# Another order of the stages of a turn in a two-layer transformer kernel on one core

### Which function is being tuned?

```python
h = tokens(x)                                      # 14 x 14 patch sums @ channel weights
h = concat([h, txt], axis=1)
h = h + L0_attn(layernorm(h))                      # 12 heads of 16; q, k, v, probabilities, output rounded
h = h + L0_ffn(layernorm(h))                       # routed: 41 tokens by attention, the others by a mix; then gelu MLP 768
h = h + L1_attn(layernorm(h))                      # 12 heads of 16, softmax
h = h + L1_ffn(layernorm(h))                       # one shared and three routed experts of 384, two by top-k
return h                                           # (32, 273, 192) float32
```

### What does the change do?

The list `TURN` is replaced by another order of the same stages; nothing else is touched. On TensorE, n2f moves behind qk0.1, and v1 to ahead of ey.1 and mx.0; gate comes after four mx; the mx stand in runs of two to five; a0.2 goes ahead of the runs of mx behind dy.0, a0.3 ahead of c1, a0.5 ahead of fd; s1.0 and s1.1 follow one another; pv.0 comes ahead of them; pv.1 moves between a2.6 and a2.7; mg moves behind ob.1; n3f behind ey.8; pr0 goes ahead of dy.3, and rtr follows dy.3. On VectorE, cw moves ahead of n0s, n0n behind n2n; on GpSimd n1s ahead of n0n. The pool stages, with their loads on SP, move as the list shows.

```diff
--- before.py
+++ after.py
@@ -49,13 +49,13 @@
 TURN = """
-tok n4s n4n n0s n0n n4f n1s n2n qk1.0 qk1.1 n2f cw v2 n0f qk0.0 qk0.1 ey.0 ez.0 ey.1 mx.0 mx.1 v1 mx.2 ez.1 gate mx.3
-n1n mx.4 k1 mx.5 v0 mx.6 a0.0 mx.7 pool.0 cl.0 cl.1 ey.2 ez.2 mx.8 mx.9 rta a0.1 dy.0 pk0 mx.10 r1 pk1 mx.11 mx.12
-ey.3 mx.13 mx.14 vs ez.3 s1.0 mx.15 gt cl.2 mx.16 cl.3 a0.2 pool.1 mx.17 mx.18 mx.19 mx.20 mx.21 s1.1 ey.4 mx.22 ey.5
-ez.4 mx.23 pv.0 mx.24 mx.25 ez.5 t1.0 cl.4 og.0 t1.1 mx.26 mx.27 rtb mx.28 mx.29 c1 mx.30 cl.5 a0.3 mx.31 mx.32 mx.33
-mx.34 mx.35 ct cl.6 mt dy.1 a2.0 a2.1 a2.2 a2.3 wo a2.4 a2.5 pw.0 os.0 a2.6 a2.7 ob.0 a2.8 a2.9 pw.1 a2.10 pool.2 cl.7
-os.1 mg pool.3 a2.11 pool.4 ob.1 ey.6 n3s ey.7 ez.6 pw.2 os.2 ey.8 n3n n3f ez.7 ez.8 a0.4 dy.2 f0.0 pv.1 ob.2 og.1
-cl.8 cl.9 f0.1 f0.2 pr1 ey.9 ez.9 fd a0.5 pool.5 cl.10 ey.10 cl.11 ey.11 n5s ez.10 n5n pv.2 og.2 ez.11 n5f dy.3 pr0
+tok n4s n4n n4f cw n0s n1s n2n n0n qk1.0 qk1.1 v2 n0f qk0.0 qk0.1 pool.0 n2f ey.0 v1 ez.0 ey.1 mx.0 mx.1 mx.2 n1n mx.3
+gate ez.1 mx.4 k1 pool.1 mx.5 v0 a0.0 mx.6 mx.7 ey.2 cl.0 cl.1 ez.2 mx.8 mx.9 mx.10 rta a0.1 cl.2 dy.0 pk0 r1 cl.3
+a0.2 mx.11 mx.12 mx.13 mx.14 mx.15 pk1 ey.3 ez.3 mx.16 mx.17 mx.18 gt vs mx.19 mx.20 pv.0 mx.21 mx.22 s1.0 s1.1 mx.23
+mx.24 og.0 ey.4 ez.4 mx.25 ey.5 ez.5 t1.0 mx.26 mx.27 mx.28 t1.1 rtb mx.29 mx.30 cl.4 cl.5 a0.3 mx.31 c1 mx.32 mx.33
+mx.34 mx.35 ct mt dy.1 a2.0 wo a2.1 a2.2 a2.3 pool.2 pool.3 a2.4 a2.5 cl.6 cl.7 pw.0 os.0 a2.6 pv.1 og.1 a2.7 ob.0
+a2.8 pool.4 a2.9 pw.1 os.1 a2.10 a2.11 ob.1 mg n3s n3n ey.6 ey.7 ez.6 pw.2 os.2 ey.8 ez.7 pool.5 ez.8 n3f a0.4 cl.8
+cl.9 dy.2 f0.0 f0.1 ob.2 f0.2 ey.9 ez.9 pr1 a0.5 n5s n5n cl.10 cl.11 fd ey.10 pv.2 ey.11 og.2 ez.10 n5f ez.11 pr0 dy.3
 rtr
 """.split()
```

### What does the profiler show before the change?

The page is one execution under the profiler, slowest core; times in us unless marked ns, Lnnn a source line. Parts: engine busy times, 40 slices in busy tenths (PEclk is TensorE's granted clock), DMA queues, the critical chain, the costliest instruction groups (busy, mean ns, idle before and its releaser), DMA issues.

```text
span 4888.1 us, 70094 instructions
## 1 busy us (share of the span) xinstructions
PE 4106.4 (84%) x27744; PEld 3173.8 (65%) x27744; DVE 2643.1 (54%) x7217; ACT 1747.0 (36%) x2774; POOL 398.9 (8%) x523
## 2 busy tenths in 40 slices
PE   2678888888888888888888888888888888888888
PEld 1556666666666666666666666666666666666666
DVE  2346555555555555555555555555555555556443
ACT  1223333433333333333334333333333343333332
POOL 2100000000000000000000000000000000000000
PEclk8668898888889988899888889888889899889888
DMA  4011111011111111111101111101111101111000
GB/s 112 23 29 34 26 35 29 27 30 32 26 35 32 30 25 30 29 32 32 32 24 30 35 26 32 32 24 29 36 26 32 32 24 33 32 26 19 13 13 4
DMA packets 154046, 147.13 MB, mean 30 GB/s; under 512 B 64359, under 2 KB 132026, under 8 KB 153722
## 3 DMA queue, kind: packets, MB, share of 16 engines
q1 hardware_dynamic: 153722, 142.64, 13.4%
HBM read 87.28 MB, written 7.91 MB: 19 GB/s over the span
## 4 chain that ended last, share of the span: by engine, by line
PE 58%; DVE 19%; SPq 5%; POOL 5%; ACT 5%; issue 5%; DMA 4%; DVEq 0%; POOLq 0%; ACTq 0%
PE area_n L1031 12%; PE area_m L1031 9%; PE area_a L1023 9%; PE area_b L1023 5%; SPq L451 5%; PE area_n L1248 4%; DMA k1s<-scratch 3%; DVE xn L730 3%; DVE mx L927 2%; PE area_n L1055 2%; PE area_a L1106 2%; PE area_m L1198 2%; ACT pT_both L655 2%; DVE part L744 2%; PE area_a L1031 1%
## 5 line engine op out<-in xcount | busy, mean ns | idle before, releaser
L927 DVE TENSOR_REDUCE mx<-area_n 91x1 f32<-91x273 f32 x1152 | 467.0, 432 | 361.1 <-PE area_n L1248 356.5
L1031 PE MATMUL area_n<-w_dn,hid 128*91 128x192 f32 x2304 | 476.4, 370 | 68.9 <-DVE mrow L932 33.5
L1023 PE MATMUL area_a<-xT,w_gu 96*128 96x273 f32 x1536 | 442.5, 435 | 68.9 <-ACT pa L600 52.4
L1031 PEld LDWEIGHTS area_n<-w_dn,hid 128*91 128x91 f32 x2304 | 411.6, 184 | 117.4 <-issue 87.2
L1248 PE MATMUL area_n<-k1s,q1s 96*91 96x273 bf16 x1152 | 349.1, 353 | 146.8 <-DMA k1s<-scratch 98.5
L1023 PEld LDWEIGHTS area_a<-xT,w_gu 96*128 96x128 f32 x1536 | 312.3, 211 | 175.8 <-ACT pa L600 62.7
L1023 PE MATMUL area_b<-xT,w_gu 96*128 96x273 f32 x1536 | 387.8, 395 | 0.0
L600 ACT ACTIVATE pa<-area_a,scal 91x820 bf16<-91x820 f32 x192 | 180.0, 938 | 544.1 <-PE area_a L1106 492.1
L1248 PEld LDWEIGHTS area_n<-k1s,q1s 96*91 96x91 bf16 x1152 | 144.4, 139 | 287.7 <-DVE mx L927 131.3
L1023 PEld LDWEIGHTS area_b<-xT,w_gu 96*128 96x128 f32 x1536 | 287.8, 191 | 59.7 <-issue 0.3
L990 DVE SCALAR_TENSOR_TENSOR outb<-area_n,cwt,outb 91x192 f32<-91x192 f32 x288 | 102.0, 407 | 396.0 <-PE area_n L1031 396.0
(11 more groups left out here) (242 smaller groups left out, 7550.3 us busy)
## 6 DMA issues: line engine op xcount, KB each, us to landing
img<-in_x SPq DMA_DIRECT2D x192, 392.0 KB, 3.5
q1s<-scratch SPq DMA_DIRECT2D x192, 102.4 KB, 3.5
k1s<-scratch SPq DMA_DIRECT2D x192, 102.4 KB, 4.3
out<-outb SPq DMA_DIRECT2D x32, 204.8 KB
q0s<-scratch SPq DMA_DIRECT2D x128, 25.6 KB, 3.3
k0s<-scratch SPq DMA_DIRECT2D x128, 25.6 KB, 2.0
pooled<-pooled_dram SPq DMA_DIRECT2D x128, 9.2 KB
tokens<-in_txt SPq DMA_DIRECT2D x32, 57.8 KB
```

Of the source, the lines that this page charges most:

```text
L927: v.tensor_reduce(mx[:, k:k + 1], N[0:TC, k % 2, 0:T], AX.X, ALU.max)\
L1023: last = mm(area[x][0:rows_, j, 0:n], w(j, kc), rhs[:, kc, 0:n], start=(kc == 0), stop=(kc == NK - 1))
L1031: last = mm(by_token(x)[:, c, :], lhs(i, c), w_, start=(i == 0), stop=(i == len(w) - 1))
```

### How fast was the old version?

| stage | TensorE (line) | what the others do |
|---|---|---|
| tok | patch sums @ channel weights into M (L1069) | ScalarE copies the tokens |
| n0, n2, n3, n4, n5 + s, n, f | f: transposes of the normalized tokens (L1014) | s: VectorE's statistics, GpSimd's power (L530, L532); n: VectorE normalizes (L730); f: ScalarE copies |
| qk1.0, qk1.1 | layer 1's query and key projection into A, B (L1023) | ScalarE adds the bias; VectorE splits each into three bf16 parts (L914 to L916); SP stacks them with 6 DMAs each into q1s and k1s (L451) |
| cw | none | VectorE: expert weights in 16 small instructions (L961 to L976) |
| v2, v0, v1 | value projections (L1031) | VectorE adds the bias or rounds |
| qk0.0, qk0.1 | layer 0's query and key projection (L1023) | VectorE rounds, SP stacks (L444) |
| ey.0 to ey.11, ez | gate and up of the experts (L1023), 8 matmul instructions in A or B | ScalarE: silu (L668); ez: VectorE multiplies and releases the area (L980) |
| mx.0 to mx.35 | layer 1's scores, for their row maximum: one matmul into N (L1248) | VectorE: a reduction (L927) |
| gate, rta, rtb, pk0, pk1, gt | routing, small matmuls (L1125, L1139, L1145, L1152, L1160, L1023, L1167) | VectorE's ranking in rta, ScalarE's exp in gate, its copy in gt |
| k1, s1, t1, c1, ct, wo, mg | attention of the 41 chosen tokens and the mix (L1023, L1179, L1189, L1198, L1014, L1209, L1031) | ScalarE's exponentials in s1; VectorE reads mg twice (L883, L887) |
| a0.0 to a0.5, cl, pv.0 to pv.2, og, pr0 | layer 0's scores of two heads at a time on 16 rows of the array (L1106), weighing on 32 columns (L1055), output projection (L1031) | ScalarE copies the scores (L600), VectorE clamps (cl, L783) and rounds (og, L792 to L796) |
| mt, a2.0 to a2.11, pw, os, ob, pr1 | layer 1's maxima transposed (L1253), scores (L1046), weighing (L1055), sums (L1269), projection (L1031) | ScalarE's exponentials (L655), VectorE's reciprocals (L938) |
| f0.0 to f0.2, fd | layer 0's MLP up (L1023) and down (L1031, 36 matmul instructions) | ScalarE: gelu |
| dy.0 to dy.3 | the experts' down projection (L1031), into N | VectorE adds to the output (L987, L990) |
| rtr | layer 1's router (L1279), into N | VectorE, then ScalarE's exp, which cw needs |
| pool.0 to pool.5 | none | VectorE sums the next image's patches (L744), SP loads the image after that |

### What did the forecast say?

Bound by start-up, 28 full turns of 145.4 us and a tail, with TensorE busy nearly throughout; stretches +0.7 -2.7 +2.6 -0.4 -1.2 = -1.0, taken as -1.5, times 30 is -45: 4845 us, own range 4810 to 4880.

### What happened to the run time?

Faster: a run takes 0.56% less time than it did.

The changed kernel takes 4867.97 us (median of 6 runs, 4854.58 to 4869.04), the kernel before 4892.41 (4887.49 to 4898.83, 6 runs): a ratio of 0.9944, 95% interval 0.9931 to 0.9957. The sign was forecast, the size was not: 24 us of the 45. In the profiled executions the span falls from 4888.1 to 4865.9 us, by 22.2, and that lies in three places. The first full turn's tok comes 17.6 us earlier (379.2, now 361.6), the 28 full turns together are 6.9 shorter (145.42 each, now 145.18), the tail is 2.3 longer. The prediction looked for nearly all of it in the full turns.

What follows compares the result with a forecast made beforehand.

Steps and rivals of the forecast that it cites:

- tok to mx.0: Turn's start up to the first score: keys come later behind n0n, mx.0 at 27.5 instead of 26.8 us, +0.7 a turn.
- sum of 144.4: Length of a full turn in us after adding the five stretches' changes, -1.0 together; 143.9 was then taken.
- 0.75 by which the keys were to slide: Ahead of mx.0: split, q and k issues and landing all slide 0.75 us, n0n now standing between n2n and split.
- mx.0 to ey.2: Second stretch: v1 and gate's wait go, a half-clock stretch stays over k1 and v0; 11.0 us, -2.7 a turn.
- ey.2 to pk0: Third stretch: mx.10 waits (+0.4) and dy.0 meets half clock (+2.2); 11.1 us, +2.6 a turn.
- first rival: Clock stays up: no fall ahead of dy.0 and ey.3, turn 140.2 us in the middle, time 4735 us; chance 20%.
- pk0 to dy.1: Fourth stretch: a0.2's wait and some half clock go, ey.3 and followers meet half clock (+4.0); 31.2 us, -0.4 a turn.
- dy.1 to tok: Last stretch: waits at ey.10, dy.3, n3f, pv.1 go, new ones at ey.6 and rtr; 63.6 us, -1.2 a turn.
- second rival: Thin work in one place: lone wide stages after mx runs meet half clock, turn 146.1 us, time 4929 us; chance 25%.
- factor of 30: Whole kernel: -1.5 us a turn times 28 full turns plus partial ones at both ends counted as two, -45 us.
- sign of being wrong altogether: Anywhere in the turn: a wait of over 2 us where the prediction names none would make it wrong altogether.

Runs made afterwards that it cites:

- k5: The changed kernel with only GpSimd's addition of n0n issued later, at r1 behind dy.0: 4831.0 us, ratio to the kernel before 0.9881.
- k3: The changed kernel with cw alone moved back behind the key split on VectorE: 4741.7 us, ratio to the kernel before 0.9695.
- k35: The changed kernel with both edits of k3 and k5, cw back and GpSimd's addition later: 4699.3 us, ratio to the kernel before 0.9621.
- x2: First half alone: the changed order up to dy.1, the order before from there on: 4940.6 us, ratio to the kernel before 1.0107.
- x1: Second half alone: the order before up to dy.1, the changed order from there on: 4916.3 us, ratio to the kernel before 1.0046.
- k3m: k3 with mg one place back as before, behind a2.10 and ahead of a2.11 and ob.1: 4858.4 us, ratio to the kernel before 0.9934.
- x1 with fillers: x1 with four unread fp32 matmuls a turn in TensorE's wait ahead of mx.0: 4837.4 us, ratio to the kernel before 0.9887.
- k2: The changed kernel with n0n and cw back as before: 4766.2 us; with seven unread matmuls a turn added as fillers: 4772.4 us.

### Why was the prediction right, and where it was off?

*Sign and chance.* Faster was the likelier side and 4868 lies in the range. That it lies there is luck in part: the forecast's -1.5 a turn came out as -0.25, 7 us in all, which with nothing else would have given about 4885, outside the range. The rest came from the start and the tail, 15 us, for which the prediction had 3.

*tok to mx.0* is the step that failed: +0.7 forecast, +1.9 measured, 28.8 for 27.5. The other four stretches were off by -1.2 to +1.0, and their errors nearly cancel (-0.5), so this 1.3 alone is more than the 0.8 by which the turn missed the sum of 144.4. Taking 143.9 for that sum made another 0.5. "GpSimd gets n1s ahead of n0n's addition, which costs nothing: that addition feeds pr0, far away" looked only at who needs the result. k5 shows its price, 1.0 at mx.0 and 37 us in the time. The row that said so stood in the earlier trace rows: n2n takes 2.03 for what n0n does in 0.95, and GpSimd's timeline of before has the reason beside it:

```profile
2570.66 1.40 POOL L535 TENSOR_TENSOR hb<-h,rows 91x576 f32<-91x576 f32 x1
```

What was said of cw, "it fits into waits, since n2n still starts when GpSimd hands over its factors", was right as a sentence and misleading: n2n starts 10.65 after tok, 10.59 before, but without cw ahead of n0s it starts at 8.3 (k3). The same list as after with cw back is 2.6% faster than after. The 0.75 by which the keys were to slide was n0n's 0.95 less 0.2 for which no reason was given; in k5, with the addition away, mx.0 comes at 27.8, not 27.5. "This stretch doesn't depend on the clock" holds for after, whose wait at mx.0 is 2.8 in the mean (1.5 forecast), but no longer for k35, where mx.0 comes at 26.4 behind a key projection of 3.6 and at 25.8 behind one of 2.0 to 2.1.

*mx.0 to ey.2*: 11.3 for 11.0; v1, the gate's wait and a half clock over k1 were priced well (k1 3.85, on the half-clock bound in every turn).

*ey.2 to pk0*: 9.9 for 11.1. dy.0 was taken at half clock always (+2.2), since thin stretches of 4 us were said all to lead to a fall; it met one in 13 of 28 turns, 4.0 in the mean instead of 3.16, +0.85. Here the first rival was right in 15 turns, elsewhere not: ey.3 averages 3.5.

*pk0 to dy.1*: 32.2 for 31.2. The a0.2 wait went, ey.4 is at full clock and didn't wait for s1.0's exponentials (0.8 had been put down). But c1, 3.00 before, runs into the half clock and averages 3.85; I had left the clock there as it was.

*dy.1 to tok*: 62.9 for 63.6, every wait named is gone, the two new ones are 1.27 and 1.25 (1.0 and 1.2 forecast).

*The second rival* (thin work in one place, slower) had the mechanism: ey.3 takes 1.5 us more than before, s1.0, c1 and dy.0 0.8 to 0.9 each, and with the 1.2 less at ey.4 and smaller differences that makes the 1.8 us of busy time that took the waits' gain back. Its runs of mx also wait for VectorE, 2.8 a turn more. Its sign, ey.4 at 3.5 or more, did not show. By its turn of over 145.4 it would have won with the first half alone (x2, where dy.0 takes 5.1 and c1 3.9 in the mean). x1 is over 145.4 too, but by the longer half clock behind mx.0 in the old list, not by this.

*The factor of 30.* The partial turns were counted as two full ones, 3 us. They gained 17.6 at the start and lost 2.3 in the tail. Of the gain 10.7 lie in the turn that holds only layer 0's attention and feed-forward (113.3, now 102.7; x1 110.25, x2 106.8, so both halves have part in it), 7.5 in the next (149.9, now 142.35).

*The sign of being wrong altogether*, a wait of over 2 us where none is named, would be met by n4f, which waits 2.60 for VectorE in the turn shown; but it did so before as well (2.46), and the prediction's list of waits left it out.

Open is why a turn mostly keeps to a few lengths (136.6, 140.1, 143.4, 146.7 and 149.9 in these kernels; in k3m 9 of 28 lie over 0.5 from all of them); a gain of 1 us shows as some turns that are 3.3 shorter, and x1's loss as more of the longer ones. That the granted clock sets some of a turn's length, x1 with fillers shows; how it makes these steps, no run here settles.

### What carries over to other kernels?

Price a moved step on every engine by what runs beside it there as well as by who needs its result: a GpSimd addition of 1.4 us that nobody waits for cost 1.1 us on VectorE and 37 us in the time. Where a chain is on the path (here norm, split, transfer, first score), take out of its way all else on its engines, even if nothing looks late for it. Look, too, at what a moved stage leaves between its neighbours on the other engines (k3m). And where the clock falls behind small matmuls, a wait removed is worth its length only if the wide stages behind it don't move into the half clock: read busy time and waits apart over all full turns, since each half of this change loses alone.

### What did the runs show of the hardware?

Three kinds of VectorE instructions took 1.08 to 1.09 us longer beside a GpSimd addition: the cast 1.53 for 0.44, the two-input addition 1.80 for 0.72, the normalization 2.03 for 0.95. The statistics, 0.86 beside one and 0.87 without, did not. GpSimd can lose too: where its addition began while VectorE's two-input addition ran, it took 1.81 instead of 1.40. The Trainium skill, "SBUF — State Buffer", section "SBUF: two separate sides", says that the two engines share a pair of ports as an exclusive lock, which an instruction holds from start to end (VectorE's if it has two SBUF inputs or runs in a mode that takes both ports), while the other waits. The trace agrees: in the changed kernel the cast, 0.44 long by itself, ends 0.31 after the addition does (2558.25 and 2557.94), as if it had begun near its end. That the cast and the normalization, with one tensor each to read, run in such a mode, no run here shows.

Fillers made a kernel faster by 1.6% (x1), with the granted clock at 1.00 behind them, where it had been 0.50; in k2 they bought nothing, since a later stage and their own 4.0 us a turn took it.

In k3m the clock fell to half at ey.8, which waited 1.60, in 27 of 28 full turns; in k3, where ey.8 does not wait, in none.
